# Switched attention: outputs of all experts, gated in columns, in place of slots and indirect transfers

### What does this kernel compute?

```python
H, E, P, K = (8, 8, 128, 2)

def _get_sel_gate(x, w, route_scale):
    logits = jnp.einsum('bsd,ed->bse', x, w).astype(jnp.float32)
    raw = logits.reshape(x.shape[0], x.shape[1], H, E)
    probs = jax.nn.sigmoid(raw)
    vals, idx = jax.lax.top_k(probs, K)
    vals = vals / jnp.clip(vals.sum(-1, keepdims=True), 1e-09)
    vals = vals * route_scale
    gate = (jax.nn.one_hot(idx, E, dtype=vals.dtype) * vals[..., None]).sum(-2)
    return gate
```

### What was edited?

The slots, the tiles and every indirect transfer of the stage go, and with them the counting that gave each row its slot. In their place the outputs of all 8 experts are computed for every token, as the values already were. The output gates of a head are turned on TensorE, stored in DRAM and loaded again as rows broadcast to all 128 partitions, two experts by 448 tokens at a time (a unit; 4 units a chunk, 128 in all, one each slot). The context is made already turned (columns are tokens) and, unlike before, is normalised ahead of the product, on the probabilities. VectorE multiplies the context columns by the gates of a unit, ScalarE copies the result to fp32r, GpSimd subtracts to get the rest, and TensorE multiplies by the output weights of the two experts as split fp32r products, 12 matmuls of 448 columns a unit, that add up over a chunk's 4 units in two banks. VectorE adds the two banks into an SBUF buffer that runs over the heads; at the end it is turned back and added to x. A head's 8 output matrices are loaded as one and split into two fp32r parts, half by ScalarE, half by VectorE.

```diff
-def prepare_head(nc, dve, ch, ramp, scale, ex, h, gate, best, second, work, sel1, sel2, chosen, chosen_ready, gts,
-                 both, both_ready, counted, count_bank, cnt, count_read, scan0, scan1, place, over, steps_of, tiles, end0,
-                 end1, passed_by, tile_at, owner_f, owner, owner_ready, slot_f, slot, slots_ready, E):
-
-    groups, tile_count = 2 * B, owner_f.shape[1]
+def choose_gates(nc, dve, ch, ramp, scale, ex, h, gate, best, second, work, sel1, sel2, chosen, chosen_o, gates_turned,
+                 chosen_ready, E):
...
-    value = [a[:].rearrange("p (b o) -> p b o", o=2) for a in (best, second)]
-    for k in range(2):
-        nc.vector.tensor_copy(gts[:, h, k, :], value[k][:, :, 1])
-        ch.link(nc.vector.tensor_tensor((scan0, scan1)[k][:], sel[k][:, :, 0, :],
-                                        value[k][:, :, 0].unsqueeze(2).broadcast_to([T, B, E]), ALU.mult))
+    for sel, value in ((sel1, best), (sel2, second)):
+        ch.link(nc.vector.tensor_mul(value[:], value[:], work[:]))
         yield
-    nc.vector.tensor_add(chosen[:], scan0[:], scan1[:]).then_inc(chosen_ready, 1)
...
+    sel = [a[:].rearrange("p (b o) e -> p b o e", o=2) for a in (sel1, sel2)]
+    nc.vector.tensor_tensor(chosen[:], sel[0][:, :, 0, :], sel[1][:, :, 0, :], ALU.add)
+    wait(dve, gates_turned, h)
+    for c in range(NC):
+        part = slice(c * CB, (c + 1) * CB)
+        last = nc.vector.tensor_tensor(chosen_o[:, c].rearrange("p e j -> p j e"), sel[0][:, part, 1, :], sel[1][:, part, 1, :],
+                                       ALU.add)
+    last.then_inc(chosen_ready, 1)
...
-    TILES = slot_tiles(E)
-    SB = ST // P
-    HALVES = 2 * B
-    TILE_SLOT = 14
+    EU = 2
+    UNITS = E // EU
+    ALL = HS * NC * UNITS
     RING = 3
-    LOADS = 6
-    FETCH = 6
...
-        gts = s.sb("gts", [T, HS, 2, B])
...
-        slots_x = [s.dram(f"slots_x{i}", [TILES * ST, PW]) for i in range(2)]
-        slots_y = [s.dram(f"slots_y{i}", [TILES * ST, D]) for i in range(3)]
+        chosen_o = s.sb("chosen_o", [T, NC, E, CB])
+        gt = s.sb("gt", [P, T])
+        gt_rows = [s.dram(f"gt_rows{i}", [P * T]) for i in range(3)]
+        gb = [s.sb(f"gb{i}", [P, EU, CT]) for i in range(RING)]
+        gh, gl = ([s.sb(f"{n}{i}", [P, EU, CT], F32R) for i in range(2)] for n in ("gh", "gl"))
+        yt = s.sb("yt", [P, DC, TOK])
...
+        ow = [s.sb(f"ow{i}", [P, E, D], F32R) for i in range(2)]
...
-        VALUES, TILE_Y, TILE_X, QUERIES, COUNTS, SCORES, TURNED = 0, 2, 3, 4, 5, 6, 7
+        VALUES, OUTPUTS, QUERIES, SCORES, TURNED = 0, 2, 4, 6, 7
...
+        SLOTS = HS * B
+        LAST = (HS - 1) * NC
+        END = SLOTS + 3 * CB
+        V_AT, O_AT, QK_AT = {3: 0, 5: 1}, {7: 0, 9: 1}, 14
+
+        def attended(g):
+
+            n = g // CB - 1
+            return (n, g % CB) if 0 <= n < HS * NC else None
+
+        def gated_at(g):
+            u = g - 2 * CB
+            return u if 0 <= u < ALL else None
+
+        def multiplied_at(g):
+            return gated_at(g - 1)
+
+        def added_at(g):
+
+            u = gated_at(g - 2)
+            return u // UNITS if u is not None and u % UNITS == UNITS - 1 else None
+
+        def turned_at(g):
+
+            return {max(SLOTS + 1 + c, (LAST + c) * CB + 14): c for c in range(NC)}.get(g)
...
-            def load_tile(g):
...
+            def load_o(h):
+                wait(sp, ow_low, h * 2)
+                sp.dma_start(o_raw, o_w[h * E:(h + 1) * E].rearrange("e p d -> p e d")).then_inc(o_loaded, 16)
+
+            def store_gates(h):
+                sp.wait_ge(gt_ready, h + 1)
+                wait(sp, gated, (h - 2) * NC * UNITS)
+                sp.dma_start(gt_rows[h % 3].rearrange("(r t) -> r t", t=T), gt[:]).then_inc(gt_stored, 16)
+
+            def load_gates(u):
+
+                h, at = u // (NC * UNITS), u % (NC * UNITS)
+                if at == 0:
+                    sp.wait_ge(gt_stored, (h + 1) * 16)
+                wait(sp, low_ready, u - RING + 1)
+                sp.dma_start(gb[u % RING][:].rearrange("p e s -> p (e s)"),
+                             rows(gt_rows[h % 3][at * EU * CT:(at + 1) * EU * CT], P)).then_inc(gb_loaded[u % RING], 16)
...
-            def scatter(n):
...
-            def fetch(j):
...
+            def low(u):
+                pool.wait_ge(high_ready, u + 1)
+                pool.tensor_tensor(gl[u % 2][:], gb[u % RING][:], gh[u % 2][:].bitcast(F32), ALU.subtract)\
+                    .then_inc(low_ready, 1)
...
-            def turn(g):
...
-            def product(g):
...
+            def outputs(u):
+                n, i = u // UNITS, u % UNITS
+                if n % NC == 0:
+                    pe.wait_ge(ow_low, n // NC * 2 + i * EU // EH + 1)
+                pe.wait_ge(low_ready, u + 1)
+                if i == 0:
+                    wait(pe, y_read, n)
+                for e in range(EU):
+                    for m in range(DC):
+                        last = split_product(nc, ps[:, OUTPUTS + m, 0:CT],
+                                             [a[:, i * EU + e, m * P:(m + 1) * P] for a in ow],
+                                             [a[u % 2][:, e, :] for a in (gh, gl)],
+                                             i == 0 and e == 0, i == UNITS - 1 and e == EU - 1)
+                last.then_inc(unit_done, 1)
+
+            def turn_rows(c):
+
+                pe.wait_ge(y_read, LAST + c + 1)
+                if c == 0:
+                    pe.wait_ge(v_act, SLOTS)
+                    pe.wait_ge(v_dve, SLOTS)
+                if c == 1:
+                    pe.wait_ge(qk_ready, HS * NC * 2)
+                wait(pe, var_ready, c - 1)
+                for j in range(CB):
+                    for m in range(DC):
+                        at = (c * CB + j) * T
+                        last = nc.tensor.transpose(ps[0:T, y_bank(c) + j // 2, j % 2 * D + m * P:j % 2 * D + (m + 1) * P],
+                                                   yt[:, m, at:at + T], ident[:])
+                last.then_inc(y_turned, 1)
...
+                    values(p, b, 0)
+                u = multiplied_at(g)
+                if u is not None:
+                    outputs(u)
+                if p < HS:
+                    values(p, b, 1)
+                c = turned_at(g)
+                if c is not None:
+                    turn_rows(c)
...
-            def store_turned(g):
...
-            def store_product(g):
...
+                    wait(act, gated, (n - 1) * UNITS)
+                    nc.scalar.copy(ct[n % 2][:], ps[:, TURNED, 0:CT]).then_inc(ct_ready, 1)
+
+            def high(u):
+                act.wait_ge(gated, u + 1)
+                wait(act, unit_done, u - 1)
+                nc.scalar.copy(gh[u % 2][:], gb[u % RING][:]).then_inc(high_ready, 1)
...
-            def combine(j):
...
+                    nc.vector.tensor_tensor(pr[:], pr[:], ri[:].unsqueeze(2).broadcast_to([T, CB, T]), ALU.mult)\
+                        .then_inc(normed, 1)
+
+            def by_gates(u):
+                n = u // UNITS
+                dve.wait_ge(gb_loaded[u % RING], (u // RING + 1) * 16)
+                dve.wait_ge(ct_ready, n + 1)
+                nc.vector.tensor_tensor(gb[u % RING][:], gb[u % RING][:], ct[n % 2][:].unsqueeze(1).broadcast_to([P, EU, CT]),
+                                        ALU.mult).then_inc(gated, 1)
+
+            def add_columns(n):
+                c = n % NC
+                dve.wait_ge(unit_done, (n + 1) * UNITS)
+                banks, cols = ps[:, OUTPUTS:OUTPUTS + DC, 0:CT], yt[:, :, c * CT:(c + 1) * CT]
+                if n < NC:
+                    nc.vector.tensor_copy(cols, banks).then_inc(y_read, 1)
+                else:
+                    dve.wait_ge(y_read, n - NC + 1)
+                    nc.vector.tensor_tensor(cols, banks, cols, ALU.add).then_inc(y_read, 1)
```

More of the change, by code:

```diff
@@ L2129, in prepare_head @@
[L2129 to L2155, removed]
@@ L2165, in prepare_head @@
[L2165 to L2174, removed]
@@ L2208, in stage_switch @@
         chosen = [s.sb(f"chosen{i}", [T, B, E]) for i in range(2)]
-        gts = s.sb("gts", [T, HS, 2, B])
[L2210 to L2216, removed]
-        slots_x = [s.dram(f"slots_x{i}", [TILES * ST, PW]) for i in range(2)]
-        slots_y = [s.dram(f"slots_y{i}", [TILES * ST, D]) for i in range(3)]
+        chosen_o = s.sb("chosen_o", [T, NC, E, CB])
[4 more added lines that the diff above has]
+        yt = s.sb("yt", [P, DC, TOK])
         vw = [[s.sb(f"vw{b}{i}", [P, DC, E * PW], F32R) for i in range(2)] for b in range(2)]
+        ow = [s.sb(f"ow{i}", [P, E, D], F32R) for i in range(2)]
         qkw = [s.sb(f"qkw{i}", [P, DC, 2 * P], F32R) for i in range(2)]
         qk = xt
-        v = s.sb("v", [T, B, PW])
+        v = s.sb("v", [T, 2 * CB, PW])
         vt = [s.sb(f"vt{i}", [T, EH, PW]) for i in range(2)]
@@ L2230, in stage_switch @@
         ri = s.sb("ri", [T, CB])
[L2231 to L2236, removed]
```

(151 more changed lines are left out.)

309 lines of the change are left out of this document (56 added, 253 removed).

### What did one profiled run look like?

One profiled execution on the slowest core, in us unless ns is written; L12 is line 12 of the kernel. 1 busy time (PEld: TensorE's weight loads), 2 busy tenths in 40 slices (PEclk: granted clock), 3 DMA queues, 4 the chain that ended last, 5 costly groups with the idle time before them and its releaser, 6 DMA issues. The chain is left out here.

```text
span 2893.5 us, 49939 instructions
## 1 busy us (share of the span) xinstructions
PE 2268.4 (78%) x15043; PEld 1776.9 (61%) x15043; DVE 1655.3 (57%) x4694; ACT 1354.9 (47%) x3498; POOL 679.9 (23%) x772
## 2 busy tenths in 40 slices
PE   7689999589998788869999878877676767676541
PEld 5467777479997555547777756655555555555320
DVE  2366777658885566647666777444545454543323
ACT  2166667456664455537666734433333333333220
POOL 3100000101113100010000014244444444444444
PEclk9799999799999899979999999987878787888765
DMA  3076564227662100026666341443434343333454
GB/s 98 3 157 121 121 122 107 63 85 225 215 203 87 44 1 0 0 58 135 123 122 126 94 114 48 136 135 119 132 118 131 119 128 117 117 114 117 130 170 122
DMA packets 277706, 316.71 MB, mean 109 GB/s; under 512 B 71441, under 2 KB 235234, under 8 KB 277538
## 3 DMA queue, kind: packets, MB, share of 16 engines
q1 hardware_dynamic: 253506, 261.41, 33.7%
q0 software_dynamic: 24032, 53.25, 6.3%
HBM read 209.24 MB, written 105.32 MB: 109 GB/s over the span
## 5 line engine op out<-in xcount | busy, mean ns | idle before, releaser
L793 ACT ACTIVATE cross_pr<-cross_sc,cross_mn 112x375 f32<-112x375 f32 x512 | 310.5, 607 | 231.7 <-DVE cross_mn L883 230.8
L883 DVE CUSTOM_DVE_ANT_0 cross_sc<-cross_ps,cross_masked 112x375 f32<-112x375 f32 x512 | 273.2, 544 | 176.9 <-PE cross_ps L681 156.0
L2394 POOL DMA_INDIRECT switch_slots_x<-switch_ctx,switch_slot x256 | 249.9, 976 | 508.8 <-ACT switch_ctx L2573 439.4
L2635 DVE SCALAR_TENSOR_TENSOR switch_vt<-switch_ps,switch_chosen,switch_vt 112x128 f32<-112x128 f32 x512 | 144.2, 345 | 359.7 <-remote 197.0
L2509 PE MATMUL switch_ps<-switch_ow,switch_ct 128*128 128x256 f32 x672 | 214.4, 449 | 155.2 <-ACT switch_ct L2578 88.3
L104 PE MATMUL switch_ps<-switch_vw,switchgates_xh 128*112 128x512 f32 x512 | 227.9, 445 | 90.0 <-DVE switch_vt L2635 42.7
L2406 POOL DMA_INDIRECT switch_fetched<-switch_slots_y,switch_slot x256 | 242.0, 945 | 190.5 <-issue 72.9
L689 PE MATMUL cross_ps<-all_ident,cross_pr 112*125 112x112 f32 x1536 | 255.3, 275 | 23.8 <-DVE cross_pt L890 22.0
L2509 PEld LDWEIGHTS switch_ps<-switch_ow,switch_ct 128*128 128x128 f32 x672 | 141.1, 221 | 203.3 <-ACT switch_ct L2578 101.6
L689 PEld LDWEIGHTS cross_ps<-all_ident,cross_pr 112*125 112x125 f32 x1536 | 232.9, 189 | 45.5 <-DVE cross_pt L890 28.0
L681 PE MATMUL cross_ps<-cross_k,cross_q 96*112 96x376 f32 x512 | 222.0, 434 | 13.8 <-DMA cross_k<-cross_k_dram 10.8
(11 more groups left out here) (409 smaller groups left out, 5481.1 us busy)
## 6 DMA issues: line engine op xcount, KB each, us to landing
experts_w_raw<-in_L_ffn_w_dram SPq DMA_DIRECT2D x42, 1024.0 KB, 5.4
switch_slots_y<-switch_y_out SPq DMA_DIRECT2D x168, 256.0 KB
cross_k<-cross_k_dram SPq DMA_DIRECT2D x96, 375.0 KB, 8.1
cross_k_dram<-cross_ks SPq DMA_DIRECT2D x32, 750.0 KB, 4.6
switch_rows_in<-switch_slots_x SPq DMA_DIRECT2D x168, 128.0 KB
switch_ow<-in_L_ffn_o_w_dram SPq DMA_DIRECT2D x168, 128.0 KB
all_place<-in_ctx_dram SPq DMA_DIRECT2D x32, 375.0 KB
cross_q<-cross_q_dram SPq DMA_DIRECT2D x192, 56.0 KB, 4.4
```

The costliest lines, as they stand in the source:

```text
L793: nc.scalar.activation(pr[:, h % NB, :], sc[:, h % NB, :], ACT.Exp, bias=mn[parity][:, h:h + 1], scale=-1.0, accum_out=rs[parity][:, h:h + ...
L883: nc.vector.tensor_tensor_reduce(out=sc[:, h % NB, :], in0=ps[0:T, SCORES + h % 2, 0:S2], in1=mask_of[:], scale=-0.25, scalar=3e38, op0=AL ...
L2394: pool.indirect_dma_start(out=slots_x[h % 2], out_offset=at, in_=ctx[n % 2][:, j, :], in_offset=None)\
L2635: last = nc.vector.scalar_tensor_tensor(out=part, in0=ps[0:T, VALUES + 1, e * PW:(e + 1) * PW], scalar=chosen[h % 2][:, b, EH + e:EH + e + ...
```

### How fast was the old version?

| | |
|---|---|
| median of 3 runs | 2897.28 us |
| the profiled execution | 2895.34 us |
| its span | 2893.5 us |
| TensorE busy | 2268.4 us (78%) |
| VectorE busy | 1655.3 us (57%) |
| ScalarE busy | 1354.9 us (47%) |
| GpSimd busy | 679.9 us (23%) |
| first value product of the stage | 1700.1 us |
| last value product of the stage | 2703.0 us |
| scatters, indirect | x256, 976 ns each |
| gathers, indirect | x256, 945 ns each |

### Did it help?

The kernel now needs 7.4% less time.

The changed kernel takes 2683.93 us (median of 4 runs, 2682.9 to 2684.85) against 2897.09 us before (4 runs); the ratio is 0.9263 with an interval of 0.9242 to 0.9284. It is 213 us faster. The profiled execution has a span of 2681.2 us, 212.3 us less than before.

What follows compares the result with a forecast made beforehand. The prediction took TensorE to set the pace of the new last stage: 1700 us before it, 902 us of slots and 56 us of drain sum to 2658 us; likeliest time 2680 us, range 2600 to 2790 us.

Steps and rivals of the forecast that it cites:

- the indirect transfers, the loads and stores of tiles and the waits between them: Old last stage, 1700.1 to 2893.5 us: no engine is full, and these end last; the change removes them all.
- The new slot, 7.2 us: Each of the last stage's 128 slots takes 7.2 us, some waiting between engines included, against 7.8 us before.
- 20 us off for the first eight slots: Last stage: the first eight slots have no outputs, so 128 x 7.2 - 20 = 902 us.
- The terms of the slot: Per new slot: output products 0.20 us each, TensorE 6.5 us, VectorE about 5.3 us, GpSimd's subtraction 2.1 us.
- TensorE's own 6.5 us: TensorE per new slot: value products 2.8, output products 2.4, queries 0.6, attention 0.7, together 6.5 us.
- About what the old tile products and turns needed.: Last stage: TensorE's new work, 6.5 us a slot, is about equal to its old work there.
- TensorE sets the pace: New slots: TensorE, at 6.5 us of work, bounds them, ahead of VectorE at 5.3 and GpSimd at 2.1 us.
- The 0.7 us a slot that I had added for waiting: New slots: some waiting between engines, on top of TensorE's 6.5 us, gives 7.2 us a slot.
- The clock: New slots: TensorE is dense enough to hold a granted clock near 1, against 0.83 in 1900:2000 before.
- The drain, 56 us: After the slots: 12 short slots of about 3 us and about 20 us of ending, 56 us in place of 190.
- The likeliest time: Whole kernel: 2680 us, set above the 2658 us sum since waits between four engines rarely stay that small.
- The prediction's way to a slower kernel: New slots: steps run one after another, VectorE and GpSimd hinder each other; 9.8 us a slot, 3010 us; slower 0.05.

### Why the prediction held, and where a step of it did not

The main cause of the 213 us is that the change removes 512 indirect transfers of GpSimd, whose form stopped the other engines. Two runs of the kernel before show it, both with tile loads and gathers that read weight tensors and so need no row sent through DRAM: with the transfers still indirect it took 2899.5 us, with plain transfers of the same bytes on the same queue 2491.2 us. Without any of them it took 2483.5 us, 414 us less than before; the new stage gives 200 us of that back.

- **What held the old stage.** The prediction named "the indirect transfers, the loads and stores of tiles and the waits between them", that is, a chain of transfers that end last. Half of this failed. The loads and stores of tiles held nothing up: with the indirect transfers and the waits on their data taken out, the old stage had TensorE busy for 97 of 100 us. Nor did it help to drop the waits for rows that travel through DRAM while the transfers stayed indirect (2899.5 us); what those waits would cost with plain transfers no run shows. It is the indirect form that stops the rest: with tiles and gathers reading weights VectorE still stood still 29 times with no known releaser, 258 us in all and up to 15 us at a time, about once every four slots. In one such stop all its inputs had been there for over 11 us. With GpSimd busy for 44 us in 100 no engine had looked full; a light load can still stop its neighbours.
- **The new slot, 7.2 us, and 20 us off for the first eight slots.** That is 902 us for 128 slots, 7.05 us each; measured were 909 us, 7.10 each. With outputs running a slot took 7.34 us, and the first eight, at 3.75 us each, saved 29 us, so two small misses offset each other. The terms of the slot held: an output product follows the next after 0.20 us, GpSimd's subtraction takes 2.13 us for the 2.1 us that were scaled from a longer one, and VectorE is busy for 5.0 us a slot (68.4 of 100 us at 7.34 us a slot in 1900:2500) against 5.3 us. TensorE's own 6.5 us held as well: with its longest wait nearly gone a slot took 6.52 us in 1900:2500, with TensorE busy for 98% of the time.
- **"About what the old tile products and turns needed."** This was too kind to the new products. Free of indirect transfers, the old slot takes 5.36 us; free of its longest wait, the new one takes 6.32 us. The new work costs 0.96 us a slot, 123 us in all, of which the shorter drain gives 17 us back. The sum did not suffer from this or from the wrong cause of the old stage's time, because it was built from the new terms alone.
- **"TensorE sets the pace", with some waiting.** Only partly so. With one output product in place of three, 210 us of its work gone, the kernel gained 78 us. The 0.7 us a slot that I had added for waiting had no row behind it; that it came close was luck. It was not spread over four engines either. Nearly all of it is one wait and its effect on the clock: at the start of each chunk TensorE stands for 2.7 us until VectorE, busy with attention and gating, adds the last chunk's two banks. With that addition moved to the front of VectorE's slot and nothing else changed, the kernel takes 2584.8 us, 99 us less than the changed one. Of the 30 such waits, 81 us, 15 us stay; the mean clock over the slots rises from 0.96 to 1.00, worth some 36 us of 909 (an estimate).
- **The clock.** Expected near 1, found at 0.96 over the slots. It drops right behind 18 of the 29 longest of these waits. In one of them the products stand 0.20 us apart behind the wait, and 1.3 us after its end they are 0.37 us apart. The Trainium skill, "TensorE: Matmul & The Clock Gate" (Part 1), describes a gate with two levels that follows how busy the array has been; the trace agrees, with products 0.37 us apart at the lower level and 0.20 us at the upper.
- **The drain, 56 us.** Measured 67.2 us. The sum of spans was thus 2658 us for a measured 2681.2 us: the drain is 11 us longer, the slots 7 us, and the start 5 us. The likeliest time was set 22 us above the sum, for waits between engines, and the measurement met it within 4 us. That was luck: half of the 23 us is the longer drain.

The prediction's way to a slower kernel, a chain of gate, copy, subtraction and product in each slot, did not come about. A piece of it did: GpSimd's subtraction holds up additions of VectorE (0.43 us alone, 2.02 us beside it in one case).

The old stage with plain transfers runs 193 us faster than the changed kernel, but it is no alternative: plain transfers go to fixed rows and cannot sort rows by expert. The change won by leaving the indirect form, not by making the output experts cheap.

### What carries over to other kernels?

Before a stage with gathers and scatters is redesigned, replace the indirect transfers by plain ones of the same size in a trial kernel; here this edit, made where nothing depended on rows sent through DRAM, told the price of the form (408 us) apart from that of the bytes and of the work around them. Idle times whose releaser the profile doesn't know, coming at a fixed rhythm on several engines at once, are worth matching against what GpSimd issues. In a new pipeline, put the instruction that frees a bank of the fullest engine first in its neighbour's slot: here the order of two independent steps on VectorE was worth 99 us.

### What did the runs show of the hardware?

**Trains of indirect transfers.** One indirect transfer of 112 rows occupied GpSimd for 0.95 to 0.98 us, with 0.30 us to the next; a plain one of the same rows 0.53 us. In trains of 14 to 16 indirect ones VectorE stood still for up to 15 us, with no releaser in the profile, and mostly went on 2 to 3 us behind the last transfer; with plain ones that idle time was gone. The Trainium skill, "DMA: Bandwidth & Descriptors" (section SWDGE vs HWDGE vs iDMA), has software on GpSimd generate the descriptors of direct and indirect transfers alike. The measured difference between the two forms shows that this alone cannot be the reason. What the engines wait for in a train stays open. Whether single indirect transfers with pauses between them would be harmless wasn't shown either, since the run that was to spread them did not do so in time.

**GpSimd's subtraction holds VectorE's two-input instructions.** In the kernel after, timeline of GpSimd and of VectorE:

```profile
2211.74 2.13 POOL L2286 TENSOR_TENSOR switch_gl<-switch_gb,switch_gh 128x896 fp32r<-128x896 f32 x1 [5.48 <-ACT switch_gh L2467]
2217.93 2.25 POOL L2286 TENSOR_TENSOR switch_gl<-switch_gb,switch_gh 128x896 fp32r<-128x896 f32 x1 [4.06 <-ACT switch_gh L2467]
```

```profile
2212.13 2.02 DVE L2528 TENSOR_TENSOR switch_v_half<-switch_vt 112x256 f32<-112x256 f32 x1
2214.19 0.29 DVE L2532 TENSOR_TENSOR switch_v<-switch_v_half 112x128 f32<-112x128 f32 x1
...
2218.25 1.98 DVE L2112 TENSOR_TENSOR switch_second<-switch_second,switch_work 112x32 f32<-112x32 f32 x1
...
2224.92 0.43 DVE L2528 TENSOR_TENSOR switch_v_half<-switch_vt 112x256 f32<-112x256 f32 x1
```

An addition that takes 0.43 us by itself takes 2.02 us when it starts inside the subtraction, and a product of 32 columns takes 1.98 us; both end within 0.3 us of the subtraction's end. VectorE's gating of the values, which has one input in PSUM, is never held, though some of it runs beside a subtraction: 339 to 353 ns in all 512 cases (minimum, median, maximum).

```profile
L2523 DVE SCALAR_TENSOR_TENSOR switch_vt<-switch_ps,switch_chosen,switch_vt x512: 339/343/353, 1708.2 to 2615.7; 112x128 f32<-112x128 f32 x171
```

The mean of the addition rose from 425 ns before to 704 ns. The Trainium skill, "GPSIMD Engine Reference" (1. Specifications), says that GpSimd shares its SBUF interfaces with VectorE and contends with VectorE instructions that have two SBUF inputs; the trace agrees.
